# Splitting Q and K inside the attention's batches instead of in a stage before it

## What was changed

`split_parts` goes. Each batch's parts are made inside `attend`: ScalarE makes the rounded parts between the exponentials, VectorE takes the rests of batch 0, GpSimd those of the others. The Sync queue stores the parts of a batch and loads them again. In DRAM a row is now one of the 16 places (head parity and element) of one batch with all eight head pairs, 8 x 256 x 2 B = 4 KB. A load takes all copies of one Q part, or all K parts of a group, in one DMA: 12 in a batch in place of 24. Q and K in float32 stay in SBUF through `attend`.

```diff
-    split_parts(nc, C, A.QT, A.KT)                      # in all four stages
+    parts = sb("parts", [P, 2, 2, 3, S], BF16)
+    rest = sb("rest", [P, 2, S])
 def load(n):
+    sp.wait_ge(parts_stored[n % 2], 96 * (n // 2 + 1))
     for s0, count, qp, kp in STACK:
         for x in range(2):
-            for k in range(count):
-                rows = slice(64 * x + HD * (s0 + k), 64 * x + HD * (s0 + k + 1))
-                sp.dma_start(QS[rows, p, :, :], parts(0)[x][qp]).then_inc(stacked[p], 16)
-                sp.dma_start(KS[rows, p, :, :], parts(1)[x][kp + k]).then_inc(stacked[p], 16)
+            rows = slice(64 * x + HD * s0, 64 * x + HD * (s0 + count))
+            sp.dma_start(flat(QS[rows, p, :, :]), piece(0, x, qp).unsqueeze(0).to_broadcast([count, HD, NG * S])).then_inc(stacked[p], 16)
+            sp.dma_start(flat(KS[rows, p, :, :]), piece(1, x, slice(kp, kp + count))).then_inc(stacked[p], 16)
+def store(n):
+    sp.wait_ge(lo, 2 * n + 2)
+    for w in range(2):
+        for k in range(3):
+            sp.dma_start(C.qk_parts[w, k, :, n, :, :].rearrange("r g t -> g r t"), parts[:, n % 2, w, k, :]).then_inc(parts_stored[n % 2], 16)
-load(0)
-load(1)
-place_max(0)
-load(2)
+store(0)
+load(0)
+store(1)
+load(1)
+store(2)
+load(2)
+store(3)
+place_max(0)
+store(4)
 for n in range(B):
     if n + 3 < B:
         load(n + 3)
     if n + 1 < B:
         place_max(n + 1)
+    if n + 5 < B:
+        store(n + 5)
 # VectorE, after its fills of KS (and QS with a key mask): rests of batch 0
+for w in range(2):
+    dve.wait_ge(hi, w + 1)
+    nc.vector.tensor_tensor(rest[:, w, :], source(w, 0), parts[:, 0, w, 0, :], ALU.subtract).then_inc(rest1, 1)
+for w in range(2):
+    dve.wait_ge(mid, w + 1)
+    nc.vector.tensor_tensor(rest[:, w, :], rest[:, w, :], parts[:, 0, w, 1, :], ALU.subtract).then_inc(rest2, 1)
 # GpSimd
+for n in range(1, 4):
+    rests(n)                                           # four subtractions, 128 x 256
 for n in range(B):
+    if n >= 1:
+        rests(n + 3)
     pool.wait_ge(a_max, 16 * n + 16)
 # ScalarE
+for n in range(2):
+    split_hi(n)
+    split_mid(n)
+    split_lo(n)
 for n in BATCHES:
     keep_max(n + 1)
     weights(n, 7)
+    split_hi(n + 5)                                    # two copies each, 128 x 256
     weights(n + 1, 0)
     weights(n + 1, 1)
+    split_mid(n + 5)
     weights(n + 1, 2)
     weights(n + 1, 3)
+    split_lo(n + 5)
-C.qk_parts = nc.dram_tensor("qk_parts", (2, 3, P, TOK), BF16, kind="Internal").ap()
+C.qk_parts = nc.dram_tensor("qk_parts", (2, 3, 2 * HD, B, NG, S), BF16, kind="Internal").ap()
```

More of the change, by code:

```diff
@@ L871 @@
 TWO_BF16_ONES = float(np.array([0x3F803F80], np.uint32).view(np.float32)[0])
[L874 to L910, removed]
 def value_columns(C, n, q=None):
@@ L924, in attend @@
     KB = KR + 3
-    LOADS = 4 * sum(n for _, n, _, _ in STACK) + (2 if A.key_mask is not None else 0)
+    LOADS = 4 * len(STACK) + (2 if A.key_mask is not None else 0)
     NP = 4
@@ L928, in attend, with body @@
     SPAN = P + S if A.causal else 2 * S
-    def body(stacked0, stacked1, stacked2, stacked3, ones_set, half_set, a_ready, a_max, nm_ready, nm_turned, nm_kept, m_placed, b_ready, p_ready, pv_done, inverted, o_normed, y_ready, added, own_p, own_d):
+    def body(stacked0, stacked1, stacked2, stacked3, ones_set, half_set, a_ready, a_max, nm_ready, nm_turned, nm_kept, m_placed, b_ready, p_ready, pv_done, inverted, o_normed, y_ready, added, own_p, own_d, hi, rest1, mid, rest2, lo, stored_even, stored_odd):
         stacked = (stacked0, stacked1, stacked2, stacked3)
@@ L942, in body @@
             rec, oT = sb("rec", [P, S]), sb("oT", [P, S])
+            parts = sb("parts", [P, 2, 2, 3, S], BF16)
+            rest = sb("rest", [P, 2, S])
             block = s.enter_context(nc.Block())
+            parts_stored = (stored_even, stored_odd)
+            source = lambda w, n: (A.QT, A.KT)[w][:, n * S:(n + 1) * S]
             bankA = C.ps[0:2]
@@ L955, in load @@
                     p = n % NP
-                    parts = lambda w: C.qk_parts[w, :, :, n * S:(n + 1) * S].rearrange("k (g x d) t -> x k d g t", x=2, d=HD)
+                    piece = lambda w, x, k: C.qk_parts[w, k, HD * x:HD * (x + 1), n, :, :].rearrange("r g t -> r (g t)" if isinstance(k, int) else "k r g t -> k r (g t)")
+                    flat = lambda m: m.rearrange("r g t -> r (g t)")
+                    sp.wait_ge(parts_stored[n % 2], 96 * (n // 2 + 1))
                     sp.wait_ge(ones_set, SETS * (p + 1))
@@ L1162, in _, with rests @@
                 st = Steps(pool, own_p)
+                def rests(n):
+                    if not 0 < n < B:
+                        return
+                    for w in range(2):
+                        pool.wait_ge(hi, 2 * n + w + 1)
+                        pool.wait_ge(lo, 2 * n - 1 + w)
+                        nc.gpsimd.tensor_tensor(rest[:, w, :], source(w, n), parts[:, n % 2, w, 0, :], ALU.subtract).then_inc(rest1, 1)
+                    for w in range(2):
+                        pool.wait_ge(mid, 2 * n + w + 1)
+                        nc.gpsimd.tensor_tensor(rest[:, w, :], rest[:, w, :], parts[:, n % 2, w, 1, :], ALU.subtract).then_inc(rest2, 1)
+                pool.wait_ge(rest2, 2)
+                for n in range(1, 4):
+                    rests(n)
                 for n in range(B):
+                    if n >= 1:
+                        rests(n + 3)
                     pool.wait_ge(a_max, 16 * n + 16)
@@ L1195, in weights, with split_hi, split_mid, split_lo @@
                     nc.scalar.activation(PT[:, sl % 4, :, 0:SPAN], bankB[sl % 2][:, :, 0:SPAN], ACT.Exp, scale=A.scale).then_inc(p_ready, 1)
+                def split_hi(n):
+                    if not known(n):
+                        return
+                    for w in range(2):
+                        if n >= 2:
+                            act.wait_ge(parts_stored[n % 2], 96 * (n // 2))
+                            act.wait_ge(rest2, 2 * n - 2)
+                        nc.scalar.activation(parts[:, n % 2, w, 0, :], source(w, n), ACT.Copy).then_inc(hi, 1)
+                def split_mid(n):
+                    if not known(n):
+                        return
+                    for w in range(2):
+                        act.wait_ge(rest1, 2 * n + w + 1)
+                        nc.scalar.activation(parts[:, n % 2, w, 1, :], rest[:, w, :], ACT.Copy).then_inc(mid, 1)
+                def split_lo(n):
+                    if not known(n):
+                        return
+                    for w in range(2):
+                        act.wait_ge(rest2, 2 * n + w + 1)
+                        nc.scalar.activation(parts[:, n % 2, w, 2, :], rest[:, w, :], ACT.Copy).then_inc(lo, 1)
+                for n in range(2):
+                    split_hi(n)
+                    split_mid(n)
+                    split_lo(n)
                 for n in BATCHES:
@@ L1207, in attend @@
     run_stage(nc, ["stacked0", "stacked1", "stacked2", "stacked3", "ones_set", "half_set", "a_ready", "a_max", "nm_ready", "nm_turned", "nm_kept", "m_placed", "b_ready", "p_ready", "pv_done", "inverted",
-                   "o_normed", "y_ready", "added", "own_p", "own_d"], body)
+                   "o_normed", "y_ready", "added", "own_p", "own_d", "hi", "rest1", "mid", "rest2", "lo", "stored_even", "stored_odd"], body)
 def l1_prepare(nc, C, A):
@@ L1257, in l1_xattn @@
         layer_norm(nc, C, C.HT, clear=C.VZ[:, :, :])
-        split_parts(nc, C, C.HT, C.CT)
         A = Core()
+        A.QT, A.KT = C.HT, C.CT
         with ExitStack() as s:
@@ L1374, in l2_xattn @@
             A.v_bias = None
-            with ExitStack() as s2:
-                A.QT, A.KT = sbuf(nc, s2)("QT", [P, TOK]), sbuf(nc, s2)("KT", [P, TOK])
-                project_qkv(nc, C, A)
-                split_parts(nc, C, A.QT, A.KT)
+            A.QT, A.KT = sb("QT", [P, TOK]), sb("KT", [P, TOK])
+            project_qkv(nc, C, A)
             A.wo, A.bo = A.wo_t[:, :], A.bo_t[:, :]
@@ L2476, in l3_ffn @@
             A.MQ, A.MK = sb("MQc", [P, 2, S], BF16), sb("MKc", [P, P], BF16)
[L2477 to L2480, removed]
+            A.QT, A.KT = sb("QT", [P, TOK]), sb("KT", [P, TOK])
+            l3f_qkv(nc, C, A)
             A.scale = float(HD) ** -0.5
```

## What the kernel has to compute

```python
q, k, v = (t.reshape(b, l, 16, 8) for t in (query, keys, values))
scores = jnp.einsum('bqhd,bkhd->bhqk', q, k)
scores = jnp.where(mask == 0, jnp.float32(-1e+20), scores)
attn = jax.nn.softmax(scores / jnp.float32(E ** 0.5), axis=3)
out = jnp.einsum('bhqk,bkhd->bqhd', attn, v).reshape(b, l, e) @ W_out.T + b_out
```

## Where the time went without the edit

| | before |
|---|---|
| median of three runs | 4289.13 us |
| profiled execution | 4307.23 us, span 4305.3 us |
| PE (TensorE) busy | 3508.9 us, 82% |
| DVE (VectorE) busy | 2785.1 us, 65% |
| ACT (ScalarE) busy | 2200.4 us, 51% |
| POOL (GpSimd) busy | 1365.9 us, 32% |
| DMA packets | 132936, of them under 512 B 56010, under 2 KB 124632 |
| moved by DMA | 77.76 MB |

### Profiler output for the unedited kernel

The page is one execution under the profiler, slowest core; times in us unless marked ns, Lnnn a source line. Parts: engine busy times, 40 slices in busy tenths (PEclk is TensorE's granted clock), DMA queues, the critical chain, the costliest instruction groups (busy, mean ns, idle before and its releaser), DMA issues. The chain is left out here.

```text
span 4305.3 us, 70557 instructions
## 1 busy us (share of the span) xinstructions
PE 3508.9 (82%) x23314; PEld 2213.5 (51%) x23314; DVE 2785.1 (65%) x8756; ACT 2200.4 (51%) x5112; POOL 1365.9 (32%) x1044
## 2 busy tenths in 40 slices
PE   4834962586998899889989997999799967966888
PEld 3711331233776477557746774677477623433455
DVE  4665658565886688578848884877588645545533
ACT  1022421244886588568847873887488622323321
POOL 1210000003663466156606651664256300000000
PEclk6856975687998999999999998999899977976889
DMA  0004200321000000000010000000000004103100
GB/s 21 1 5 84 28 6 2 67 25 32 5 4 16 17 4 5 23 9 5 4 28 5 4 5 28 4 5 4 27 5 4 4 35 46 17 7 78 19 26 10
DMA packets 132936, 77.76 MB, mean 18 GB/s; under 512 B 56010, under 2 KB 124632, under 8 KB 132572
## 3 DMA queue, kind: packets, MB, share of 16 engines
q1 hardware_dynamic: 132572, 73.21, 8.7%
HBM read 52.35 MB, written 13.64 MB: 15 GB/s over the span
## 5 line engine op out<-in xcount | busy, mean ns | idle before, releaser
L1767 PE MATMUL psum<-Wqkv,xs 128*128 128x512 f32 x1152 | 629.7, 635 | 86.0 <-DVE xs L1882 54.0
L1990 POOL TENSOR_TENSOR t<-qk,TB 128x512 f32<-128x512 f32 x384 | 571.2, 1509 | 57.3 <-ACT sqk L2017 57.3
L1940 DVE CUSTOM_DVE_ANT_0 sml<-psum,win,nrq 128x160 f32<-128x160 f32 (+1 forms) x1536 | 471.6, 362 | 177.2 <-PE psum L1791 174.2
L2069 ACT ACTIVATE el<-sml,nml 128x160 f32<-128x160 f32 (+1 forms) x1536 | 510.0, 408 | 49.9 <-DVE nml L1940 48.3
L1995 POOL TENSOR_TENSOR t<-t,t 128x1024 f32<-128x1024 f32 x192 | 458.2, 2387 | 15.1
L1195 ACT ACTIVATE PT<-psum 128x1024 f32<-128x1024 f32 (+1 forms) x256 | 245.6, 969 | 404.3 <-PE psum L1038 221.1
L1998 POOL TENSOR_TENSOR t<-t,rt 128x512 f32<-128x512 f32 x192 | 204.0, 1063 | 654.7 <-DVE rt L1905 654.2
L1813 PEld LDWEIGHTS psum<-VV,pO 128*128 128x128 f32 x3072 | 379.2, 192 | 59.3 <-issue 37.3
L1813 PE MATMUL psum<-VV,pO 128*128 128x65 f32 x3072 | 389.1, 270 | 8.5 <-ACT pO L2084 6.1
L1001 PE MATMUL psum<-KS,QS 48*128 48x256 bf16 (+2 forms) x1024 | 195.9, 308 | 188.1 <-DMA KS<-qk_parts 94.2
L1791 PE MATMUL psum<-kTl,qTl 64*128 64x160 f32 (+1 forms) x3072 | 293.7, 310 | 0.0
(11 more groups left out here) (488 smaller groups left out, 6622.8 us busy)
## 6 DMA issues: line engine op xcount, KB each, us to landing
qk_parts<-parts SPq DMA_DIRECT2D x24, 512.0 KB, 2.6
QS<-qk_parts SPq DMA_DIRECT2D x384, 32.0 KB
KS<-qk_parts SPq DMA_DIRECT2D x384, 32.0 KB
Wqkv<-in_L_ffn_Wqkv_dram SPq DMA_DIRECT2D x18, 512.0 KB, 4.9
VP<-VV SPq DMA_DIRECT2D x192, 32.5 KB, 1.9
Wo<-in_L_ffn_Wo_dram SPq DMA_DIRECT2D x6, 512.0 KB, 6.1
mi<-in_mask_Bx1xSxS_ik_dram SPq DMA_DIRECT2D x1, 2048.0 KB, 8.7
WV<-in_L_ffn_expert_wv_dram SPq DMA_DIRECT2D x4, 512.0 KB
```

Of the source, the lines that this page charges most:

```text
L1767: nc.tensor.matmul(F[:, :], xs[:, u // 2 % 2, u % 2 * P:(u % 2 + 1) * P], Wqkv[:, w:w + CH], start=True, stop=True).then_inc(p_full, 1)
L1940: last = nc.vector.tensor_tensor_reduce(sm[:, c % 2, k, 0:W], SC[c % 2][:, hh, x * W:(x + 1) * W], win[:, u % 2, 0, KW - W:KW], nrq8[:, u ...
L1990: nc.gpsimd.tensor_tensor(t2[:, :, H, d * H2:(d + 1) * H2], qk[:, :, H, (1 - d) * H2:(2 - d) * H2], TB[:, u % 2, :, d * H2:(d + 1) * H2].u ...
L2069: last = nc.scalar.activation(e[:, c % 2, k, KW - W:KW], sm[:, c % 2, k, 0:W], ACT.Exp, scale=-1.0, bias=nm[:, c % 2, k:k + 1])
```

## Measured

Change in run time: +3.3%.

| | before | after |
|---|---|---|
| median of four runs | 4288.35 us | 4429.22 us (4421.62 to 4442.03) |
| ratio, 95% interval | | 1.0328 (1.0294 to 1.0363) |
| profiled execution | 4307.23 us, span 4305.3 | 4426.32 us, span 4424.5 |
| PE busy | 3508.9 us | 3513.0 us |
| packets of the Sync queue | 132572 | 107740 |

The account below looks back on a forecast made before the run. TensorE was taken to bound the attention. Shorter starts, 36 us in three stages and some 8 in the key-masked one, gave 44 us less, the moved work nearly all hidden: predicted 4244 us, range 4215 to 4270.

Parts of the forecast that it names:

- What bounds the attention: In the last attention TensorE is the limit, busy 134.2 of 155.2 us; ScalarE (52.0) and GpSimd (11.3) have room.
- the placing of the maxima would land a little earlier, worth 2 us: In the batches, half as many loads in longer rows bring it forward; about 2 us, cancelled against small stalls.
- Half as many loads in longer rows are no dearer: Loads of each batch: twelve take 4.2 us to issue and about 3 to land at the attention's start.
- The start: From split to first score matmul, 19.1 us against 31.0: 12 less in three stages, some 8 in the key-masked one.
- The work moved into the batches is hidden: Per batch of about 20 us, ScalarE copies of 2.4 us and GpSimd subtractions of 2.2 us are nearly all hidden.
- The other side: Copies ahead of exponentials TensorE waits for show 2.4 us a batch, 77 in 32 batches: 4322 us; slower at all 0.06.

## Review

### Why the prediction was wrong

**What bounds the attention.** Said: TensorE. TensorE's busy time hardly moved (3508.9 to 3513.0 us), but the forecast asked only whether ScalarE and GpSimd had room. What cost time was the Sync engine's list of DMAs, in program order, with a small transfer in it that TensorE waits for: the placing of a batch's row maxima beside its Q.

**The failed step: the placing of the maxima would land a little earlier, worth 2 us.** It lands much later, and this is the main cause of the loss of 141 us (4288.4 to 4429.2). Sync's changed order has first the store of a later batch's parts, which waits for parts that ScalarE makes in mid-batch, then the twelve loads, which that wait holds back, then the placing. TensorE's wait for placed maxima rose from 11.7 to 141.4 us. With only Sync's order altered, the placing put ahead of the load, the kernel took 4331.7 us in place of 4429.2, ratio to before 1.0073 in place of 1.0328, and the wait fell to 8 us or less. That is 98 of the 141 us by the medians, 109 by the ratios. About half of the wait is the queue and half the loads in flight: with the placing issued by ScalarE right behind its copy and the loads not moved, it was still 73.6 us, and the time 4380.8. In the batch looked at, 32 of the placing's 48 packets ran only when all but four rows of the loads had been moved, more than 4 us after the issue.

**Half as many loads in longer rows are no dearer.** Wrong once the split is merged, and the second cause. In this order of Sync's entries, cutting the 12 loads of up to 24 rows into 24 of 8 rows, with nothing else changed, took the kernel from 4331.7 to 4269.0 us, ratio 1.0073 to 0.9949: by the ratios 1.2 per cent, 53 us. Of the twelve loads one took up to 0.8 us to issue, of the 24 some 0.3, so the twelve saved little issuing (7.0 us a batch against about 8.4), and they landed later: in the last attention 14.5 us from the first load to the first matmul against 11.5, in the others 14.4 to 15.8 against 12.8 to 12.9. With the split kept as a stage and the loads issued well ahead, the same twelve loads cost the attentions nothing (820.8 us in sum against 822.9).

Why they land later: fewer DMA engines move them. Their busy share was 0.20 of 16 engines, some three, while loads of 24 rows were moved, and 0.13, some two, with those of 16 rows; with every load cut to 8 rows it was 0.45, some seven. The profile's packet counts fit this. If a load of 24 rows in one DMA has 3 completion marks, one of 16 has 2 and one of 8 has 8, and stores have 16 with the plain rows of before and 8 with the rearranged rows of after, then before there are, in 32 batches and 24 stores, 32 x 24 x (64 + 8) + 24 x (128 + 16) = 58752 packets of rows and marks, and after 32 x (192 + 52) + 192 x (128 + 8) = 33920; the difference, 24832, is that of 132572 and 107740. The Trainium skill ("DMA: Bandwidth & Descriptors", Why a DMA increments its semaphore by 16 and not by 1) says that a DMA issued from Sync or ScalarE is spread over the largest number of engines, up to 16, that divides the slowest dimension not of size one on both sides, each with one increment. For a source of [3, 8, 2048] and 24 partitions that is 3. With that rule the packets and the busy shares agree, and so does the cut into pieces of 8 rows, which added exactly the 4480 packets forecast for that run. Which engine moved what was not seen. The cut changed the number of loads together with their spread; that the gain comes from the spread and not from the number is inferred.

**The start, 12 us less in each attention, from a shorter chain of split, stores and loads.** The mechanism is there, the terms were too small. In the last attention the stretch from split to first matmul shrank from 31.0 to about 26.5 us, not to 19.1: stores 3.8 us to issue instead of 2.1, loads 7.0 instead of 4.2, and 7.1 from the last load's issue to the first matmul instead of 3; only the stores landed sooner, 1.7 us instead of 2.6. Over the four it is 112 us where it was 66 and about 70 of split stages: some 24 us less, not 44. And one cost was left out: the second batch's loads wait for its stores, which stand behind the first batch's loads, and from the first matmul to the first copy of maxima it is 18.9 us more in sum over the four attentions (78.2 for 59.3); no run here took that wait away by itself. Even with the order mended and loads of 8 rows, from the attention's start to the first exponential it is 198 us in sum where it was 146, which eats most of the 70 us that the four split stages had cost.

**The work moved into the batches is hidden.** This held. ScalarE's copies took 0.40 to 0.42 us and GpSimd's subtractions 0.67, not 0.55. With all of them in place, the placing first and the old rows, the stretch from first exponentials to last residuals was 675.5 us against 676.7, and the kernel took 4284.7 us, 0.27 per cent less than before.

**The other side, 4322 us because copies delay exponentials.** Right in sign only, and by another path: in the changed kernel the exponentials wait for TensorE, and TensorE for a DMA. With the placing first and loads of 8 rows the merge is worth 0.5 per cent (4269.0 us), not 1. The forecast's own sum, 4289 less 44, is 4245 and not 4244; nothing hangs on it.

### What to carry to other kernels

Before adding DMAs to a queue, find the small transfer in it that the bound engine waits for, and write down what will stand ahead of it: waits of other entries, issues, and bytes in flight. Put that transfer first; moving it to another engine's queue took away only about half of the wait here. Count not only DMAs and row length but how many engines a DMA is spread over: here one large DMA with an outer dimension of 3 lost to three with 8.

### What the runs showed of the hardware

- The price of issuing a DMA went with its form and not its bytes: 0.32 us for a store of 512 KB in plain rows of 128 partitions, 0.43 for one of 64 KB in plain rows, 0.57 for one of 64 KB with its rows rearranged in DRAM, mostly 0.29 to 0.31 for a load of 8 rows, up to 0.8 for one of 16 or 24.
- Two waits of TensorE that were looked at had a price behind them. Ahead of the 6.26 us wait four mask matmuls of the last attention took 0.40 us, behind it 0.61. In the 11 us behind a wait of 9.34 us, which ended at 4040.8, the granted clock was 0.50, the lower of the two levels of 1.2 and 2.4 GHz; then, with TensorE busy throughout, 0.98, the upper one; in the 11 us behind the 6.26 us wait 0.58. From the first exponential to the last residual it was 0.80 against 0.86 before the change:

```profile
4056.04 0.40 PE L1013 MATMUL psum<-MKc,identb 128*128 128x128 bf16 x4
...
4067.31 0.61 PE L1013 MATMUL psum<-MKc,identb 128*128 128x128 bf16 x4
```

```profile
4041.00:4052.00 11.00, 9.75 (x88) 5.29 (x84) 6.33 (x30) 4.84 (x9) 1.30 (x2) 0.50 0.08 21
4052.00:4060.60 8.60, 8.60 (x142) 4.83 (x140) 5.28 (x33) 3.63 (x7) 2.73 (x8) 0.98 0.27 82
...
4067.00:4078.00 11.00, 9.74 (x96) 5.18 (x93) 6.49 (x31) 5.17 (x9) 1.30 (x2) 0.58 0.08 22
```

- A smaller busy share of the DMA engines did not mean that data came sooner: in the last attention it was 0.22 before and 0.11 after for the same 35 GB/s, while from the first load to the first matmul it was 13.3 us before and 14.2 after.
